# Re-ordering weight loads, token rows and residual rows of a two-pass mixture of experts around a delta-rule layer

### Which function is being tuned?

```python
x = x + attn_a(layernorm(x))   # one head, softmax over an axis of size 1
x = x + ffn(layernorm(x))      # 8 experts, top 2, hidden 2048
x = x + attn_b(layernorm(x))   # delta rule + EMA, 4 heads, chunks of 32
x = x + ffn(layernorm(x))      # the same experts again

def ffn(x):                    # x: tokens x 1024
    p, i = top_k(softmax(x @ Wg), 2)
    for e in range(8):         # for the rows routed to e
        y = (relu(xs @ W1[e] + b1[e]) @ W2[e] + b2[e]) * p
    return scatter_add(y)

def attn_b(x):
    q, k, v = (silu(causal_conv4(x @ W.T)) for W in (Wq, Wk, Wv))
    o = (1 - mix) * delta_rule(l2norm(q), l2norm(k), v, beta) + mix * ema(v, gamma)
    return rmsnorm(o) @ Wo.T
```

### What does the change do?

1. ffn: the wait for the four guessed pieces is split by layer (`pf1`, `pf2`). The token gathers are issued before these waits. B's first four pieces, formerly in one row ahead of the tiles, go out one at a time at the end of the steps of tiles 0 to 3, and the wait for the residual's stores moves to the first of them. In ffn(0) the residual's stores wait for the guessed W2 pieces.
2. The delta layer's matrices are loaded in eight steps of two quarters each, not in four whole loads.
3. Delta layer: the last three tiles' residual rows get buffers of their own and are loaded at iterations 14 and 15. The last guessed piece of ffn(1) goes out after the first bias load of ffn(1), not at the end of the delta layer.
4. The bias table `b2_s` and the one-hot `oh8` exist twice, at partitions 0 and 32, and the two bias matmuls of a tile each use one copy.

```diff
-        b2_s = sb("b2_s", (8, D), BF16)
+        b2_s = sb("b2_s", (40, D), BF16)
-        oh8 = sb("oh8", (8, 40), BF16)
+        oh8 = sb("oh8", (40, 40), BF16)
+        last = {NT - 3: xTc[0].bitcast(F32), NT - 2: rtile, NT - 1: xTc[1].bitcast(F32)}
+        def held(t):
+            return last.get(t, rr)
+        def arrived(t):
+            return (f"crl{t - NT + 3}", 16) if t in last else ("crr", 16 * (t + 1))
...
             sp.wait_ge(S["xad"], NT)
+            sp.wait_ge(S["pf2"], 32)
             for q in range(4):
                 sp.dma_start(out=out[512 * q:512 * (q + 1), :].rearrange("(t p) d -> p t d", p=128),
...
-                if ts is not None:
+                if ts is not None and ts not in last:
                     if ts > 0:
                         sp.wait_ge(S["cso"], 16 * ts)
                     sp.dma_start(out=rr[:, :], in_=out[128 * ts:128 * (ts + 1), :]).then_inc(S["crr"], 16)
+                if i == 14:
+                    sp.wait_ge(S["cxl"], NT)
+                    sp.wait_ge(S["fpj"], 6 * (NT - 2))
+                if i == 15:
+                    sp.wait_ge(S["fpj"], 6 * NT)
+                for t in {14: (NT - 3, NT - 2), 15: (NT - 1,)}.get(i, ()):
+                    sp.dma_start(out=last[t][:, :], in_=out[128 * t:128 * (t + 1), :]).then_inc(S[arrived(t)[0]], 16)
...
                     for m in range(2):
-                        pe.matmul(pb[4 + m][:, :], oh8[0:8, j:j + 1].broadcast_to([8, 128]),
-                                  b2_s[0:8, m * 512:(m + 1) * 512], start=True, stop=False)
+                        r = 32 * m
+                        pe.matmul(pb[4 + m][:, :], oh8[r:r + 8, j:j + 1].broadcast_to([8, 128]),
+                                  b2_s[r:r + 8, m * 512:(m + 1) * 512], start=True, stop=False)
...
                 pool.wait_ge(S["rte"], g + 1)
                 bias(0)
-                pool.wait_ge(S["pfA"], 64 * (g + 1))
-                for piece in range(2):
-                    weights(0, 1, piece)
-                    weights(0, 2, piece)
+                if g == 1:
+                    early(2, 1)
                 pool.wait_ge(S["rix"], g + 1)
                 for k in range(NX):
                     tokens(k)
+                pool.wait_ge(S["pf1"], 32 * (g + 1))
+                for piece in range(2):
+                    weights(0, 1, piece)
                 for k in range(1, NB):
                     bias(k)
-                if g == 0:
-                    pool.wait_ge(S["xn2"], NT)
-                    for q in range(4):
-                        pool.wait_ge(S[f"x1s{q}"], 16)
-                    pool.wait_ge(S["oz"], 16)
-                for layer in (1, 2):
-                    for piece in range(2):
-                        weights(LEAD, layer, piece)
+                pool.wait_ge(S["pf2"], 32 * (g + 1))
+                for piece in range(2):
+                    weights(0, 2, piece)
                 for k in range(NTI + 1):
...
                         scatter(k - 1)
-                    if g == 0 and LAST_A < k <= LAST_A + 4:
+                    if k < LEAD:
+                        if g == 0 and k == 0:
+                            pool.wait_ge(S["xn2"], NT)
+                            for q in range(4):
+                                pool.wait_ge(S[f"x1s{q}"], 16)
+                            pool.wait_ge(S["oz"], 16)
+                        weights(LEAD, 1 + k // 2, k % 2)
+                    if g == 0 and LAST_A < k <= LAST_A + 8:
                         dst, src, done = ((wk_s, wkT, "cwk"), (wv_s, wvbT, "cwv"),
-                                          (wq_s, wqT, "cwq"), (wo_s, woutT, "cwo"))[k - LAST_A - 1]
-                        pool.dma_start(out=dst, in_=src).then_inc(S[done], 16)
+                                          (wq_s, wqT, "cwq"), (wo_s, woutT, "cwo"))[(k - LAST_A - 1) // 2]
+                        for part in range(2):
+                            o = 2 * D * (2 * ((k - LAST_A - 1) % 2) + part)
+                            pool.dma_start(out=dst[:, o:o + 2 * D], in_=src[:, o:o + 2 * D]).then_inc(S[done], 16)
...
             pool.wait_ge(S["b7r"], U7["p1", NT - 1])
-            early(2, 1)
             pool.wait_ge(S["tw"], TU["v", NT - 1])
```

More of the change, by code:

```diff
@@ L290, in build_nc @@
         names = (
-            *[f"lx{i}" for i in range(8)], "ldi", "ldo", "ldw", "ldcv", "ldsut", "ldg", "ldb2", "ldk", "lwv", "lwo", "pfA",
+            *[f"lx{i}" for i in range(8)], "ldi", "ldo", "ldw", "ldcv", "ldsut", "ldg", "ldb2", "ldk", "lwv", "lwo", "pf1", "pf2",
             "zm", "oz", "dv", "bar",
@@ L306, in build_nc @@
             "fpj", "fev", "fcv", "fsi", "pci", "pco", "cth", "cgt", "cssk", "cq2", "pD", "cKt", "csq",
-            "pv", "pv2", "cNt", "pS", "cot", "con", "crr", "cso", "csx", "cgs", "cgx", "cxs", "csd",
+            "pv", "pv2", "cNt", "pS", "cot", "con", "crr", "crl0", "crl1", "crl2", "cso", "csx", "cgs", "cgx", "cxs", "csd",
         )
@@ L361, in _ @@
                     sp.wait_ge(S["b7r"], U7["p1", ts])
-                    sp.dma_start(out=out[128 * ts:128 * (ts + 1), :], in_=rr[:, :]).then_inc(S["cso"], 16)
+                    sp.dma_start(out=out[128 * ts:128 * (ts + 1), :], in_=held(ts)[:, :]).then_inc(S["cso"], 16)
             sp.wait_ge(S["cso"], 16 * NT)
@@ L470, in layer2 @@
                     if k == 0:
-                        pe.wait_ge(S["ldb2"], 16 * (g + 1))
+                        pe.wait_ge(S["ldb2"], 32 * (g + 1))
                     for m in range(2):
-                        pe.matmul(pb[4 + m][:, :], oh8[0:8, j:j + 1].broadcast_to([8, 128]),
-                                  b2_s[0:8, m * 512:(m + 1) * 512], start=True, stop=False)
+                        r = 32 * m
+                        pe.matmul(pb[4 + m][:, :], oh8[r:r + 8, j:j + 1].broadcast_to([8, 128]),
+                                  b2_s[r:r + 8, m * 512:(m + 1) * 512], start=True, stop=False)
                     pe.wait_ge(S["hevA"], 2 * n + 2)
@@ L698, in scan @@
                     if t == 0 and n == 0:
-                        pe.wait_ge(S["cwo"], 16)
+                        pe.wait_ge(S["cwo"], 64)
                     for c in range(8):
@@ L713, in fill @@
                     if f < 2 and half == 0:
-                        pe.wait_ge(S[("cwq", "cwk", "cwv")[si]], 16)
+                        pe.wait_ge(S[("cwq", "cwk", "cwv")[si]], 64)
                     if half == 0:
@@ L954, in tail @@
                     act.wait_ge(S["cxs"], 16 * t)
-                act.activation(x3n[:, :], rr[:, :], AF.Identity, bias=tsd[:, 1:2],
+                act.activation(x3n[:, :], held(t)[:, :], AF.Identity, bias=tsd[:, 1:2],
                                scale=tsd[:, 0:1]).then_inc(S["cgx"], 1)
@@ L1223, in ffn @@
                 v.tensor_scalar(oh8[0:8, 0:NTI], te[0:8, 0:NTI], ioc_s[0:8, 0:1], None, ALU.is_equal)
+                v.tensor_scalar(oh8[32:40, 0:NTI], te[32:40, 0:NTI], 32.0, ioc_s[32:40, 0:1], ALU.add, ALU.is_equal)
                 v.tensor_tensor(tsame[:, 0:1], te[:, 0:1], guess[:, 0:1], ALU.is_equal)
@@ L1442, in cscan @@
                     if n == 0:
-                        v.wait_ge(S["crr"], 16 * (t + 1))
-                    r = rr[:, 512 * n:512 * (n + 1)]
+                        v.wait_ge(S[arrived(t)[0]], arrived(t)[1])
+                    r = held(t)[:, 512 * n:512 * (n + 1)]
                     v.tensor_tensor(r, r, bf7[:, :], ALU.add).then_inc(S["b7r"], 1)
@@ L1481, in tail @@
                 for m in range(2):
-                    i = v.bn_stats(tst6[:, 6 * m:6 * m + 6], rr[:, 512 * m:512 * (m + 1)])
+                    i = v.bn_stats(tst6[:, 6 * m:6 * m + 6], held(t)[:, 512 * m:512 * (m + 1)])
                 i.then_inc(S["dv"], d.up())
@@ L1555, in _ @@
             pool.dma_start(out=cols(wg_s), in_=rows(wg_d)).then_inc(S["ldg"], 16)
-            pool.dma_start(out=b2_s[:, :], in_=b2_d).then_inc(S["ldb2"], 16)
+            for r in (0, 32):
+                pool.dma_start(out=b2_s[r:r + 8, :], in_=b2_d).then_inc(S["ldb2"], 16)
             pool.wait_ge(S["lx6"], 16)
@@ L1567, in early @@
                     in_offset=IndirectOffsetOnAxis(ap=gidx[:, 0:1], axis=0),
-                    bounds_check=bc_w, oob_is_err=False).then_inc(S["pfA"], 16)
+                    bounds_check=bc_w, oob_is_err=False).then_inc(S[f"pf{layer}"], 16)
             def normed():
```

### Where does the old version spend its time?

How to read it: one execution, slowest core, us unless ns; L and a number is a source line. 1 busy time by engine, 2 the same in 40 slices (tenths; PEclk the granted TensorE clock), 3 DMA queues, 4 the chain that set the end, 5 groups by cost and what they waited for, 6 DMA issues and landing times.

```text
span 2460.0 us, 53853 instructions; the slowest of 8 cores (2414.5 to 2460.0 us)
## 1 busy us (share of the span) xinstructions
PE 2011.1 (82%) x20714; PEld 1551.2 (63%) x20714; DVE 879.4 (36%) x2284; ACT 711.9 (29%) x1743; POOL 838.2 (34%) x987
## 2 busy tenths in 40 slices
PE   1312989999989959999999999866129899999997
PEld 1212767777757648888888888753127667777774
DVE  4740222222222234555565555533502122222221
ACT  3500212111111124555555555532001111212111
POOL 0021435455444313233232322321215344554442
PEclk9555999999999979999999999977569899999999
DMA  8599484843285220011011011061284962333322
GB/s 207 112 249 159 70 149 64 183 62 53 54 143 82 36 50 19 27 53 40 32 53 40 32 37 39 27 120 39 63 148 86 212 114 53 54 53 54 54 46 43
DMA packets 88344, 197.30 MB, mean 80 GB/s; under 512 B 52176, under 2 KB 53392, under 8 KB 83232
## 3 DMA queue, kind: packets, MB, share of 16 engines
q0 software_dynamic: 71280, 141.89, 33.8%
q1 hardware_dynamic: 16816, 51.97, 6.3%
HBM read 1414.91 MB, written 66.58 MB: 602 GB/s over the span
## 4 chain that ended last, share of the span: by engine, by line
PE 69%; DMA 16%; DVE 6%; ACT 4%; issue 3%; POOL 1%; DVEq 0%; SPq 0%; POOLq 0%; ACTq 0%
PE pb L459 21%; PE pb L482 20%; PE pb L722 5%; PE pb L519 5%; DMA wA<-w1f,ix 4%; DMA wB<-w2f,ix 3%; PE pb L737 3%; PE pbt L702 3%; DMA wB<-w1f,ix 2%; PE pb L473 2%; DMA wA<-w2f,gidx 2%; PE pb L633 1%; PE pbt L442 1%; PE pb L639 1%; PE pb L620 1%
## 5 line engine op out<-in xcount | busy, mean ns | idle before, releaser
L459 PE MATMUL pb<-mix,wB 128*128 128x128 bf16 x5888 | 348.1, 223 | 27.6 <-DMA wB<-w1f,ix 27.6
L459 PEld LDWEIGHTS pb<-mix,wB 128*128 128x128 bf16 x5888 | 343.9, 100 | 39.9 <-issue 30.2
L1306 DVE TENSOR_SCALAR mix<-pb,b1c 128x128 bf16<-128x128 f32 x624 | 175.7, 344 | 528.6 <-PE pb L459 528.6
L482 PE MATMUL pb<-wB,mix 128*128 128x512 bf16 x1472 | 330.3, 383 | 11.1 <-DMA wB<-w2f,ix 11.1
L853 ACT ACTIVATE mix<-pb,b1c 128x128 bf16<-128x128 f32 x624 | 178.4, 368 | 513.2 <-PE pb L459 513.2
L459 PE MATMUL pb<-mix,wA 128*128 128x128 bf16 x4096 | 241.0, 222 | 91.8 <-DMA wA<-w1f,ix 89.5
L459 PEld LDWEIGHTS pb<-mix,wA 128*128 128x128 bf16 x4096 | 238.2, 100 | 99.2 <-issue 92.6
L482 PEld LDWEIGHTS pb<-wB,mix 128*128 128x128 bf16 x1472 | 141.0, 98 | 197.3 <-issue 37.3
L841 ACT ACTIVATE mix<-pb,gy 128x512 f32<-128x512 f32 x78 | 53.6, 688 | 692.6 <-PE pb L482 692.6
L1293 DVE TENSOR_SCALAR mix<-pb,gy 128x512 f32<-128x512 f32 x78 | 58.5, 751 | 514.5 <-PE pb L482 514.5
L482 PE MATMUL pb<-wA,mix 128*128 128x512 bf16 x1024 | 226.6, 379 | 0.0
(11 more groups left out here) (312 smaller groups left out, 2913.1 us busy)
## 6 DMA issues: line engine op xcount, KB each, us to landing
wB<-x SPq DMA_DIRECT2D x8, 1024.0 KB, 19.6
out<-wB SPq DMA_DIRECT2D x4, 2048.0 KB, 50.6
Crtile<-out SPq DMA_DIRECT2D x16, 512.0 KB, 3.4
Crr<-out SPq DMA_DIRECT2D x16, 512.0 KB, 4.8
out<-Crr SPq DMA_DIRECT2D x16, 512.0 KB, 2.6
xn_d<-mix SPq DMA_DIRECT2D x16, 256.0 KB, 11.3
xn_d<-Cx3n SPq DMA_DIRECT2D x16, 256.0 KB, 3.1
mix<-wvT POOLq DMA_DIRECT2D x1, 2048.0 KB, 16.3
```

The source lines that it names most:

```text
L459: i = pe.matmul(pb[q][:, cc * 128:(cc + 1) * 128], w1[:, o:o + 128], xT[k % 2][:, c * 128:(c + 1) * 128], start=(c == 0), stop=(c == 7))
L482: i = pe.matmul(pb[4 + m][:, :], hT[k % 2][:, (8 * p + c) * 128:(8 * p + c + 1) * 128], w2[:, c * D + m * 512:c * D + (m + 1) * 512], star ...
L1306: i = v.tensor_scalar(hT[k % 2][:, m * 128:(m + 1) * 128], pb[q][:, cc * 128:(cc + 1) * 128], b1c[k % NB][:, m:m + 1], 0.0, ALU.add, ALU.max)
```

### What were the times without the change?

| what | us |
|---|---|
| time, median of 3 runs | 2468.21 (2453.17 to 2557.11) |
| the profiled execution | 2461.59 |
| its span, slowest core (core 1) | 2460.0 |
| spans of the 8 cores | 2414.5 to 2460.0 |
| PE busy | 2011.1 (82%) |
| DMA on the chain that ended last | 16% of the span |
| loading a row tile into `rr`, median (longest) | 4.8 (25.5) |
| storing a tile of `x3n` to `xn_d`, median | 3.1 |
| storing the residual from `wB` to `out`, median of 4 parts of 2 MB | 50.6 |

### What did the forecast say?

PE, busy 82% of the span, was taken to bound the tiles, with gains where it stands behind POOL's ordered DMA stream. 37 + 28 + 17 + 5 + 12 + 8 + 10 = 117 us off about 2460 gave 2342 us, between 2312 and 2380.

### Faster or slower?

New time over old: 0.9618, so faster.

The changed kernel takes 2381.95 us (median of 4 runs, 2358.66 to 2426.83), the kernel before 2464.89 us. Some runs of either kernel are disturbed (the cores of one die end late, at a lower clock), and the comparison leaves them out, with 2358.66, 2367.90 and 2374.46 us left of the changed kernel: the ratio is 0.9618, with a 95% interval from 0.9548 to 0.9688, so the change saves 3.8%, or 94 us by 2464.89 x 0.0382. The profiled execution took 2358.66 us against 2461.59 us.

What follows compares the result with a forecast made beforehand.

Steps and rivals of the forecast that it cites:

- The wait of tile 1: Second A tile of each ffn: its 46 us wait for W1 goes, gaining 37 us in ffn(1), 28 us in ffn(0).
- The stalls of tiles 2 and 3 behind a piece: Empty loads still queue behind a piece: 9 us lost per ffn, 9 more in ffn(0) for the residual's stores.
- The delta matrices in halves: Halves land before the next tile, saving about 17 of the 19 us of stalls and slow clock there.
- An earlier start of ffn(0): Guess waits holding the token rows lasted 37 us; only some 5 us come back.
- The late residual rows: PE's wait for the late residual rows: 11.7 us come back, counted as 12.
- the last store beside the guessed piece: Store of the last normalized tile falls from 11.3 to about 3 us without the guessed piece beside it: 8 us.
- The bias pair: Takes 0.60 us; if copies in different rows overlap, up to 0.2 us for each of 78 tiles, 10 us counted.
- The strongest way to the other side: Held residual stores block POOL in tile 0, B's weights come late at tile 4, stalls only move: near 2475 us.

### Why the prediction had the cause right and the sum too large

The forecast was 2342 us within 2312 to 2380 us, from seven terms that made 117 us off 2460 us. The ratio of 0.9618 saves 94 us; from 2460 us that is 2366 us, inside the range, while the plain median of four runs, 2381.95 us, lies 2 us above it. The main cause was named rightly. **The kernel is faster above all because the second tile of each ffn no longer waits for an empty weight load that was queued behind 8 MB of another stream's weights (W1 and W2 of one expert, four pieces).** That wait stood at 43 and 46 us on the slowest core. With B's pieces put back in a row, and nothing else undone, it returned as 51 and 37 us, and the ratio to the kernel before went from 0.9618 to 0.9821, about 50 us. With the pieces moved and nothing else changed, the ratio was 0.9870, about 32 us. So this part is worth 32 to 50 us of the 94, and the other parts the rest.

Point by point, on core 1:

- **The wait of tile 1, 37 us gained in ffn(1) and 28 us in ffn(0) by the forecast, with the stalls of tiles 2 and 3 taken off: right in mechanism, too large in size.** The stretch from tile 0 to tile 5 shrank by 36.9 and 30.9 us, as forecast. But 16.5 and 13.9 us came back in tiles 5 to 13, so the net was 20 and 17 us. This is the step that failed: the argument stopped at tile 4 and left out what the fourth piece would stand in front of. In ffn(0) that piece is issued at 252.69 us, and the loads of B's next expert, for tile 6, follow at 254.00 and 256.68 us. The step of tile 6 took 33.3 and 27.5 us, where it had taken 20.1 and 15.1 us. With two pieces at a time behind tiles 0 and 1, so that the last was out by 217 us, it took 16.4 and 14.9 us, and the loss in tiles 5 to 13 fell to that of a kernel with B's pieces where they had been (20.2 against 20.4 us in ffn(0), 30.8 against 30.2 us in ffn(1)); it cost some 25 us per ffn in tiles 2 and 3 instead. Cores that lose nothing at a change of experts there give nothing back: with the pieces moved alone, core 5 ended 53.7 us ahead of a kernel with the bias copies alone, core 1 only 9.9 us. The time is that of the slowest core, and the slowest cores are those with the change of experts. One thing stays open: with the pieces in a row again, tile 6 lost nothing in ffn(1), but tiles 5 to 13 still lost 38.9 us, more than the 30.2 us.
- **The stalls of tiles 2 and 3 behind a piece, 9 us per ffn and 9 more in ffn(0): about right in ffn(1), too high in ffn(0).** Undisturbed, tiles 0 to 5 would take 65.7 us (11.4 for the first step, 9.5 for the second, three of 14.93); they take 78.1 and 75.7 us, so 12.4 and 10.0 us are lost, where 18 and 9 us were forecast. Of the 12.4 us, 4.0 are in the step of tile 0. In ffn(0) PE waits 3.74 us for tile 2 and 2.78 us for tile 3, and tile 2's layer 1 takes 8.93 us instead of 7.31 us. The forecast also took 46 us for the wait of tile 1 in both ffns; in ffn(0) it was 43 us.
- **The delta matrices in halves, 17 us forecast: 19.9 us.** On core 3 only 10.6 us (from 16.4 to 5.8 us lost), on cores 4 and 5 5 to 6 us: the halves are spread over twice as many tiles and still stall some. With whole matrices again, cores 1 to 3 lost 14 to 22 us more there than a kernel with halves on the same chip.
- **An earlier start of ffn(0), 5 us forecast: 9.5 us for the transposes, 4.8 us for layer 1.** The rows came earlier, but tile 0's own empty W1 load then made PE wait 5.74 us.
- **The late residual rows, 12 us, and the last store beside the guessed piece, 8 us: 22.6 us together.** With the rows alone put back the stretch took 12 to 13 us longer than in kernels with the late rows on the same chip. From the copy that writes the last normalized tile to VectorE's first step of ffn(1) passed 12.9 us before and 4.8 us after, 8.1 us less, with the store of 11.31 us gone from the chain. Both terms were sized well; the second is read from the traces, and no run isolates it.
- **The bias pair, 10 us forecast for an overlap that was held to be uncertain: about 17 us.** The pair went from 0.60 to 0.39 us, the step from 15.14 to 14.93 us, and 78 x 0.213 is 16.6 us. The Trainium skill, page "TensorE: Matmul & The Clock Gate", section "Part 3: Packing small matmuls — row/col tiling", says that matmuls in different row groups of the array run at the same time; the trace agrees, since a single bias matmul takes 0.37 us and the pair now 0.39 us.
- **The strongest way to the other side, stores held back so long that the stalls only move, near 2475 us: did not come.** With the stores begun behind the guesses, the median part took 20.6 us on core 1 and not 50.6 us, and POOL issued B's first piece at 196.43 us. But a part of its thought, that stalls move to later tiles, is what was missing in the sum.

The terms measured on core 1 are 17 + 20 + 20 + 10 + 23 + 14 = 104 us, with the bias copies counted for tiles 5 to 38 only, since the other steps are inside the first two. So the first two came 28 us short of their 65 us, and the others gave 15 us more than their 52 us, which hides half of the miss; that is luck. The further 10 us down to 94 us are the spread of the runs: the profiled execution, 2358.66 us, is the quickest one of the changed kernel.

### What carries over to other kernels?

In an ordered queue, an empty transfer costs what stands ahead of it: put bulk loads behind the small ones that the next step waits for, in pieces shorter than a step (here some 12 us against 15 us). Then follow the last piece too, and ask which urgent load is issued right behind it; spreading a load later trades one queue for the next. Where work depends on data, do the sum on the core whose data put the two together, since that core sets the time.

### What did the runs show of the hardware?

- An indirect load whose indices are all out of bounds moves nothing, and still its completion came behind what the same engine had issued before: PE waited 51.48 us for one behind four pieces of 2 MB, 12.82 us behind two, and 3.74 us behind one.
- A residual row tile of 512 KB on SP's queue took 25.5 us beside three guessed pieces that POOL had issued some 15 us earlier, and 4.8 us in the median. The Trainium skill, page "DMA: Bandwidth & Descriptors", section "Issuing engines are not separate DMA queues", says that transfers of all issuing engines run on the same 16 DMA engines and interleave; these numbers agree.
- The same kernel was slower on another chip: the three quickest runs of the kernel before took 2453 to 2468 us on one, the five quickest 2474 to 2502 us on the other. On the second, core 1 also lost some 8 to 9 us in tiles 13 to 28 of ffn(0), where it lost nothing on the first.
